# Rows of queries and self keys picked by 0/1 matrices on TensorE, long keys' parts stored once and spread by the sync engine

**Profiler page.** How to read it: one execution, slowest core, us unless ns; L and a number is a source line. 1 busy time by engine, 2 the same in 40 slices (tenths; PEclk the granted TensorE clock), 3 DMA queues, 4 the chain that set the end, 5 groups by cost and what they waited for, 6 DMA issues and landing times.

```text
span 805.2 us, 15227 instructions; the slowest of 8 cores (795.5 to 805.2 us)
## 1 busy us (share of the span) xinstructions
PE 640.3 (80%) x5980; PEld 272.0 (34%) x5980; DVE 509.0 (63%) x976; ACT 450.7 (56%) x599; POOL 178.5 (22%) x359
## 2 busy tenths in 40 slices
PE   4768419899997979942799989998999698988982
PEld 2424202333353323330333333443334344332321
DVE  3536109787875755422775778858887577888814
ACT  2264400578774727830035767776687476765680
POOL 3526521014012510020011045107201320000000
PEclk9568555699999859985559999999899899997896
DMA  5749880325073510073040023392208420000000
GB/s 138 189 139 173 185 94 1 106 88 125 2 104 61 160 42 2 2 106 56 0 120 1 8 75 124 51 164 84 80 2 112 80 62 1 2 2 7 1 2 7
DMA packets 35726, 55.50 MB, mean 69 GB/s; under 512 B 2386, under 2 KB 29396, under 8 KB 35526
## 3 DMA queue, kind: packets, MB, share of 16 engines
q0 software_dynamic: 5440, 29.84, 19.9%
q1 hardware_dynamic: 29928, 23.75, 11.9%
q10 hardware_dynamic: 288, 0.95, 0.4%
HBM read 33.17 MB, written 20.54 MB: 67 GB/s over the span
## 4 chain that ended last, share of the span: by engine, by line
PE 54%; DVE 16%; DMA 14%; ACT 8%; issue 5%; SPq 1%; POOL 1%; ACTq 0%; POOLq 0%; DVEq 0%
PE out_bank L1022 19%; PE work L1072 11%; DVE part_max L1340 11%; PE score L1004 9%; DMA q_parts<-q_part 5%; DMA qx<-q_parts 4%; ACT probs L1186 3%; DMA k_parts<-k_part 3%; PE work L1052 2%; PE work L1047 2%; ACT qx L1205 2%; PE work L1086 2%; DMA ctx_n<-in_ctx_dram 1%; PE work L1148 1%; PE work L1141 1%
## 5 line engine op out<-in xcount | busy, mean ns | idle before, releaser
L1340 DVE TENSOR_REDUCE part_max<-work 128x1 f32<-128x512 f32 x576 | 361.9, 682 | 141.9 <-PE work L1072 138.0
L1186 ACT ACTIVATE probs<-score 128x1024 f32<-128x1024 f32 (+1 forms) x344 | 333.8, 1023 | 89.0 <-PE score L1004 82.1
L1072 PE MATMUL work<-kx,qx 54*128 54x512 bf16 (+2 forms) x896 | 210.3, 371 | 77.4 <-DMA qx<-q_parts 45.2
L1022 PE MATMUL out_bank<-probs,vx 128*9 128x256 f32 (+1 forms) x2752 | 202.7, 410 | 11.3 <-ACT probs L1186 6.7
L1004 PE MATMUL score<-qx,kx 54*128 54x256 bf16 (+1 forms) x1376 | 143.0, 297 | 10.3 <-ACT probs L1186 6.4
L1072 PEld LDWEIGHTS work<-kx,qx 54*128 54x128 bf16 x896 | 55.5, 97 | 230.0 <-DVE part_max L1340 76.6
L1022 PEld LDWEIGHTS out_bank<-probs,vx 128*9 128x9 f32 (+1 forms) x2752 | 60.6, 93 | 97.7 <-issue 61.0
L1004 PEld LDWEIGHTS score<-qx,kx 54*128 54x128 bf16 (+1 forms) x1376 | 64.6, 102 | 71.1 <-ACT probs L1186 30.1
L1205 ACT CAST qx<-work 3x512 bf16<-3x512 f32 x80 | 45.8, 573 | 74.5 <-PE work L1100 73.1
L1564 POOL CAST max_part<-neg_max 128x8 bf16<-128x8 f32 x40 | 7.9, 197 | 312.5 <-DVE neg_max L1350 243.4
L1343 DVE TENSOR_REDUCE neg_max<-work 128x2 f32<-128x512 f32 x64 | 42.0, 689 | 46.5 <-PE work L1072 45.1
(11 more groups left out here) (134 smaller groups left out, 518.1 us busy)
## 6 DMA issues: line engine op xcount, KB each, us to landing
kx<-k_parts POOLq DMA_DIRECT2D x12, 1200.8 KB, 17.2
k_parts<-k_part POOLq DMA_DIRECT2D x6, 1200.8 KB, 9.0
k_parts<-k_part POOLq DMA_DIRECT2D x6, 800.5 KB, 7.2
ctx_n<-in_ctxT_dram SPq DMA_DIRECT2D x5, 800.5 KB, 11.2
qx<-q_parts SPq DMA_DIRECT2D x20, 192.0 KB, 3.9
k_parts<-k_part POOLq DMA_DIRECT2D x6, 400.2 KB, 6.5
q_parts<-q_part SPq DMA_DIRECT2D x10, 192.0 KB, 2.4
w_rest<-in_w_rest_dram SPq DMA_DIRECT2D x2, 930.0 KB, 9.2
```

Of the source, the lines that this page charges most:

```text
L1022: last = nc.tensor.matmul(out_bank[HEAD_SUMS * h4:HEAD_SUMS * h4 + VW, :], vx[k, j.b][0:m, tl, 4 * quad + h4, :], probs[0:m, slot, a, pair ...
L1072: return nc.tensor.matmul(o_, qx[j.b][half, pair, 128 * i:128 * i + 128], kx[k, j.b][half, pair, at:at + n], start=j.p != CAUSAL, stop=sto ...
L1186: nc.scalar.activation(probs[0:m, n % PROB_SLOTS, :, :, :], score[n % 2][0:m], ACT.Exp).then_inc(probs_ready.sem, 1)
L1340: nc.vector.tensor_reduce(part_max[:, slot, h4, i, c:c + 1], s[:], AX_X, ALU.max).then_inc(free, 1)
```

**Timings so far.**

- median of 3 runs: 807.39 us (802.8 to 808.32)
- profiled execution: 807.02 us, span 805.2 us on the slowest core (795.5 to 805.2)
- granted TensorE clock, mean by core: 0.822 to 0.835
- TensorE (PE) busy: 640.3 us (80%), 5980 matmuls
- VectorE (DVE) busy: 509.0 us (63%)
- ScalarE (ACT) busy: 450.7 us (56%)
- GpSimd (POOL) busy: 178.5 us (22%)
- DMA: 55.50 MB in 35726 packets, mean 69 GB/s
- chain that ended last: PE 54%, DVE 16%, DMA 14%, ACT 8%, issue 5%

**Computes.**

```python
x = L0(x, ctx)   # self attention, LN, cross attention on ctx, LN, FF, LN
x = L1(x, ctx)   # LN, causal self attention, LN, cross attention on ctx, LN, FF
x = L2(x, ctx, mask)  # cross attention, scores * m - (1 - m) * 1e10, LN
x = L3(x, ctx)   # linear attention with elu feature maps, LN

# every attention of L0, L1, L2:
scores = einsum("bhqd,bhkd->bhqk", Q, K) / sqrt(8)
out = einsum("bhqk,bhkd->bhqd", softmax(scores), V)
```

**Modification.** Query rows and self key rows are no longer sent through DRAM. A constant 0/1 matrix per head pair and part (`pick_q`, `pick_k`, built in the setup from the identity) multiplies the part on TensorE, three matmuls of 256 columns summed in PSUM for each pair, two pairs (one quad) per bank. ScalarE (queries, `qr`) or VectorE (self keys, `kr`) writes the bank to `qx` or `kx` with a bias column that holds the rows of ones; the rows of the maxima come out as zero, so their memsets on GpSimd go. Long keys are stored once per part (three stores instead of six copies in three DMAs), each part is read back as soon as it is stored, in 2 DMAs per row block (12 per job), and all of it is issued by the sync engine and not by GpSimd. The order of the parts in the rows changes with it. A wait for the first quad's rows replaces that for all rows. The sums of job (0, 1) are kept in the memory of `phi`, the mask's load moves behind the first layer, and PLAN is made anew with the new tasks and times (LATER 5 to 1).

```diff
-K_PART = [0, 0, 0, 1, 2, 1]
-Q_PART = [1, 2, 0, 0, 0, 1]
+K_PART = [0, 0, 0, 1, 1, 2]
+Q_PART = [2, 0, 1, 0, 1, 0]
...
+def sums_home(j):
+    return "phi" if j.p == CAUSAL or j == Job(0, B - 1) else "quad_out"
...
-LATER = 5
+LATER = 1
...
-        add("qstore", j, after=[("qsplit", j)])
-        add("qspread", j, after=[("qstore", j)])
+        made = [("qsplit", j)]
+        for quad in range(NQUAD):
+            made = [add("qr", j, quad, after=made)]
...
-        kp_d = {(k, b): nc.dram_tensor(f"k_parts{k}{b}", [len(K_PART), D, KEYS[k]], BF16).ap() for k in KEYS for b in range(B)}
-        qp_d = {(k, b): nc.dram_tensor(f"q_parts{k}{b}", [len(Q_PART), D, SQ], BF16).ap() for k in KEYS for b in range(B)}
+        kp_d = [nc.dram_tensor(f"k_parts{b}", [3, D, SK], BF16).ap() for b in range(B)]
...
+        pick_q = sb("pick_q", [128, NPAIR, 3, 2, HALF], BF16)
+        pick_k = sb("pick_k", [128, NPAIR, 3, 2, HALF], BF16)
...
 @block.sync
+                elif name == "kstore":
+                    c = task[2]
+                    wait_key_part(sp, j, c)
+                    sp.dma_start(kp_d[j.b][c], k_part[k][:, c, :]).then_inc(k_stored[c].sem, 16)
+                elif name == "kspread":
+                    c = task[2]
+                    if c == 0 and same_kind_before(j) is not None:
+                        wait_last_use(sp, same_kind_before(j))
+                        apart(sp)
+                    wait_apart(sp, k_stored[c].sem, k_stored[c].at(j))
+                    for r in [r for r in range(len(K_PART)) if K_PART[r] == c]:
+                        for a in range(2):
+                            at = HALF * a + PART_ROWS + DK * r
+                            sp.dma_start(kx[k, j.b][at:at + DK, :, :], by_head(kp_d[j.b][c], a)).then_inc(k_spread[j.b].sem, 16)
...
 @block.tensor
+                elif name in ("qr", "kr"):
+                    quad = task[2]
+                    if name == "qr":
+                        pe.wait_ge(q_split.sem, q_split.at((j, "part2")))
+                        pick, src = pick_q, q_part
+                    else:
+                        pe.wait_ge(k_split[k].sem, k_split[k].at((j, "part2", 0)))
+                        pick, src = pick_k, k_part[k]
+                    for x in range(2):
+                        for c in range(3):
+                            last = nc.tensor.matmul(banks[0][:, SQ * x:SQ * x + SQ], pick[:, 2 * quad + x, c, :, :], src[:, c, :],
+                                                    start=c == 0, stop=c == 2)
+                    last.then_inc(full[0], 1)
...
 @block.scalar
+                elif name == "qr":
+                    quad = task[2]
+                    ring.wait_ready(act, fill)
+                    if quad == 0 and j.p:
+                        wait_last_use(act, before(j))
+                    nc.scalar.activation(qx[j.b][:, 2 * quad:2 * quad + 2, :].rearrange("p h n -> p (h n)"), bank[:], ACT.Identity,
+                                         bias=ones_q[:, 0:1]).then_inc(q_rows.sem, 1)
...
 @block.vector
+                elif name == "kr":
+                    quad = task[2]
+                    ring.wait_ready(dve, fill)
+                    nc.vector.tensor_scalar(kx[k, b][:, 2 * quad:2 * quad + 2, :].rearrange("p h n -> p (h n)"), bank[:], ones_k[:, 0:1],
+                                            None, ALU.add).then_inc(k_rows.sem, 1)
...
 @block.gpsimd
-                elif name == "kstore" and k == CROSS:
-                    wait_key_part(pool, j, task[2])
-                    store_part(nc.gpsimd, kp_d[k, b], k_part[k], task[2], K_BLOCKS, KEYS[k], k_stored[k])
-                elif name == "kspread" and k == CROSS:
-                    wait_apart(pool, k_stored[k].sem, k_stored[k].at(j))
-                    for a in range(2):
-                        nc.gpsimd.dma_start(kx[k, b][HALF * a + PART_ROWS:HALF * a + ALL_ROWS, :, :], by_head(kp_d[k, b], a))\
-                            .then_inc(k_spread[k][b].sem, 16)
```

More of the change, by code:

```diff
@@ L24 @@
 AX_X = mybir.AxisListType.X
+XY = mybir.AxisListType.XY
 CORES = 8
@@ L163, in stages @@
         return [("sp", 5 * DMA_ISSUE), ("dma", 4.0)]
+    if name == "load_mask":
+        return [("sp", DMA_ISSUE), ("dma", DMA_LATENCY)]
     if name == "load_ctxn":
@@ L176, in stages @@
     if name == "kstore":
[L177 to L181, removed]
+        return [("sp", DMA_ISSUE), ("dma", 3.5)]
+    if name == "kspread":
+        return [("sp", 2 * DMA_ISSUE * K_PART.count(t[2])), ("dma", 5.0)]
+    if name == "qr":
+        return [("pe", 0.75), ("act", 0.62)]
+    if name == "kr":
+        return [("pe", 0.75), ("dve", 0.7)]
     if name == "mx":
@@ L289, in gives @@
     name, j = t[0], t[1]
-    if name == "qstore":
+    if name == "qr" and t[2] == NQUAD - 1:
         return ["q_full"]
-    if name == "kstore" and t[2] == 2:
+    if name == "kr" and t[2] == NQUAD - 1 or name == "kstore" and t[2] == 2:
         return ["k_full%d" % kind(j)]
@@ L298, in gives @@
     if name == "tsu1":
-        return ["phi" if j.p == CAUSAL else "quad_out"]
+        return [sums_home(j)]
     if name == "op":
@@ L347, in prepare_keys @@
             if label == "rest":
-                done_part = [add("kstore", j, 0, after=parts)]
+                done_part = [add("kstore", j, 0, after=parts)] if kind(j) == CROSS else []
             part = []
@@ L352, in prepare_keys @@
             parts = part
-            if label in ("part1", "part2"):
+            if label in ("part1", "part2") and kind(j) == CROSS:
                 done_part = [add("kstore", j, int(label[4]), after=parts + done_part)]
-        add("kspread", j, after=[("kstore", j, 2)] + ([last_scores(old)] if old else []))
+        if kind(j) == CROSS:
+            for c in range(3):
+                add("kspread", j, c, after=[("kstore", j, c)] + ([("kspread", j, c - 1)] if c else []) + ([last_scores(old)] if old else []))
+        else:
+            made = parts + ([last_scores(old)] if old else [])
+            for quad in range(NQUAD):
+                made = [add("kr", j, quad, after=made)]
         last = last + ([("qc", old, NQUAD - 1)] if old else [])
@@ L371, in make_plan @@
         add("qsplit", j, after=[("qproj", j)])
-        add("qstore", j, after=[("qsplit", j)])
-        add("qspread", j, after=[("qstore", j)])
-        if same_kind_before(j) is None:
-            add("clear", j, after=[("load_x", Job(0, j.b))] + ([("kspread", Job(0, B - 1))] if kind(j) == CROSS else []))
+        made = [("qsplit", j)]
+        for quad in range(NQUAD):
+            made = [add("qr", j, quad, after=made)]
+        if j.p == FIRST_CROSS.p:
+            add("clear", j, after=[("load_x", Job(0, B - 1))])
         if kind(j) == SELF:
@@ L427, in ready_time, with rows_made @@
         return max(time, free["pe"]) if engine == "pe" else time
+    def rows_made(j, quad):
+        return [("qr", j, quad)] + ([("kspread", j, 2), ("clear", Job(FIRST_CROSS.p, j.b))] if kind(j) == CROSS else [("kr", j, quad)])
     def more_maxima(k):
-        ok = [j for j in jobs if kind(j) == k and max_left[j] and ("qspread", j) in done and ("kspread", j) in done
-              and all(("clear", x) in done for x in jobs if kind(x) == k and x.b == j.b and same_kind_before(x) is None)]
+        ok = [j for j in jobs if kind(j) == k and max_left[j] and all(x in done for x in rows_made(j, max_left[j][0]))]
         if not ok or len(max_quads[k]) >= 2 and ("mt",) + max_quads[k][-2] not in done:
             return
-        at = {j: max(done[("qspread", j)], done[("kspread", j)], free["pe"]) for j in ok}
+        at = {j: max([free["pe"]] + [done[x] for x in rows_made(j, max_left[j][0])]) for j in ok}
         soonest = min(at.values())
@@ L438, in more_maxima @@
         quad = max_left[j].pop(0)
-        after = [("qspread", j), ("kspread", j)] + [("mt",) + q for q in max_quads[k][-2:-1]]
+        after = rows_made(j, quad) + [("mt",) + q for q in max_quads[k][-2:-1]]
         for pair in (2 * quad, 2 * quad + 1):
@@ L454, in more_scores @@
                 ok = [j for j in ok if kind(j) != k or j in begun]
+        begun = {sums_home(j) for j in jobs if 0 < len(exp_left[j]) < NQUAD}
+        ok = [j for j in ok if len(exp_left[j]) < NQUAD or sums_home(j) not in begun]
         if not ok:
@@ L457, in more_scores @@
         near = [j for j in jobs if kind(j) == SELF and j.p and len(exp_left[j]) == NQUAD and j not in ok
-                and done.get(("qspread", j), 1e9) <= free["pe"] + 2]
-        if near and all(kind(j) == CROSS and len(exp_left[j]) < NQUAD for j in ok) and free["pe"] < done[("qspread", near[0])] + EXP_HOLD:
+                and done.get(("qr", j, 0), 1e9) <= free["pe"] + 2]
+        if near and all(kind(j) == CROSS and len(exp_left[j]) < NQUAD for j in ok) and free["pe"] < done[("qr", near[0], 0)] + EXP_HOLD:
             return
@@ L714, in build @@
         setup_pool, setup_dve, setup_act = sem("setup_pool"), sem("setup_dve"), sem("setup_act")
```

(92 more changed lines are left out.)

69 lines of the change are left out of this document (26 added, 43 removed).

**Effect.** The kernel now needs 2.0% more time.

The changed kernel takes 824.02 us (median of 4 runs, 820.95 to 830.1) against 807.86 us before (4 runs, 802.8 to 810.31): 1.0196 times as long, 95% interval 1.0115 to 1.0276. It is slower by 2.0% (1.2 to 2.8% by the interval), though it moves fewer bytes and TensorE stands idle for less.

What follows compares the result with a forecast made beforehand. It took small query and key copies, slowed by sharing DMA engines with the long keys' spreads, to hold the kernel. 807 - 48 (copies) + 18 (added matmuls) - 10 (clock) = 767 us, 8 in 10 between 737 and 796 us.

Steps and rivals of the forecast that it cites:

- the queries' trip through DRAM: Where both batches meet at a layer's end: uncovered copies of new queries hold everything for 24.20 us and 22.13 us.
- the 40 us that were forecast: Whole kernel: net gain from 807 us to 767 us, after savings of 48 and 10 us and a cost of 18.
- 36 us of these stops: Query copies at 93.80 us and 347.86 us: 18 us of the 24 and 18 us of the 22 won.
- the long keys' stores hold the kernel for 8 us less: Store of the long keys' parts at 43.49 us: six copies become three, saving 8 of its 15 us.
- the 4 us for the first layer's own trip: First layer: 4 us more saved on its own trip, counted within the 48 us.
- the added matmuls cost 18 us: 56 fills on TensorE: 32 of them, 37 us, fall after 120 us; half, 18 us, should cost time.
- 64 were said: TensorE: 56 fills of six matmuls, 1.15 us per fill, 64 us of work together.
- a filled gap keeps the clock up: Filled TensorE gaps keep the granted clock from falling to 0.54, worth perhaps 10 us.
- The way to the other side: 64 us of matmuls and twelve queued spread issues per batch give back 48 us: near 820 us; slower by over 1%: 0.05.

**Why the prediction was wrong.**

It said 767 us, faster; the kernel takes 824 us. The main cause is the way in which the long keys are now read back: twelve DMAs of only 8 partitions per job on the sync engine's queue. They keep about half of the DMA engines' time unused (share mostly 0.4 to 0.6 while they run alone, 0.9 before), and the context loads and key stores behind them in the queue land late. With the long keys stored in six copies and read back by two DMAs of 48 partitions again, behind the last store, and all other work as in the changed kernel, the kernel took 784.4 us. With the bytes, the number of DMAs and the queue held equal, 16 partitions per DMA took 789.9 us and 8 took 816.3 us.

That the queries' trip through DRAM stopped TensorE where both batches meet a layer's end was right, and the stops were removed: TensorE's 45.2 us of waits for the query rows are gone, and the step from 345 to 376 us, where it had worked 8.26 us, now has 25.26 us of work. With the wide spread put back the kernel was 22 us faster than the kernel before, though not the 40 us that were forecast; where the other 18 us went was not traced.

The forecast counted 36 us of these stops as won in full, and this was the step that failed. It assumed that nothing else would stop TensorE in their place. The sum had no term for a transfer that waits behind the spreads, although the new code puts the context loads, the stores and the mask's load in one queue with them. TensorE waited 31.6 us for the context (2.6 before), once for 21.3 us ahead of the second batch's keys. The scores of the second layer on the long keys began at 116.2 us, where they had begun at 118.1 us; with the wide spread put back they began at 96.0 us.

That the long keys' stores hold the kernel for 8 us less because they shrink from six copies to three was wrong where it counts. The median store did land in 2.8 us (6.5 to 9.0 before), but one that the kernel waited for took 15.5 us, issued behind six spreads, and another 22.2 us, behind six spreads and a context load. Bytes were not what set the time: 36.96 MB took 824 us and, with the wide spread, 44.33 MB took 784 us. The six copies were read back 48 partitions at a time; the three were read back 8 at a time. Of the 4 us for the first layer's own trip nothing is clear: its first scores began at 27.3 us, at 27.0 us before.

That the added matmuls cost 18 us was borne out as far as the runs show it: doing them all twice, 336 more, added 20 us. The busy time of the first 336 came to 58 us, where 64 were said.

That a filled gap keeps the clock up was right in kind. From 80 to 120 us the granted clock was 0.71 for 0.54; over the span that of the slowest core was 0.848 for 0.823. Its worth of 10 us was not measured by itself. While TensorE stood for 21 us, from 76 to 96 us, the granted clock was 0.50, the 1.2 GHz level. It was 0.86 from 96 to 117 us, with TensorE at work for 18.75 us, and 0.61 from 117 to 143 us, with 17.85 us of work in 26.

The way to the other side that the prediction named, twelve spread issues per batch in the sync engine's single queue and a time near 820 us, was close in its time. It had the queue right and the rest not. It took it that the order of twelve issues delays the long keys and that TensorE pays for all 64 us of its matmuls: twelve issues per job with 16 partitions, 0.43 us each, gave 789.9 us, and a second set of the matmuls cost 20 us. It said nothing of the shape of the DMAs. A slower kernel was given 5 chances in 100, far too few: the diff showed both the shape and the queue. That the time came out near 820 us is in part luck.

The Trainium skill, in "DMA: Bandwidth & Descriptors", section "Why a DMA increments its semaphore by 16 and not by 1", says that a DMA is split over the largest number of engines up to 16 that divides the slowest dimension of both its sides. By that rule an 8-partition spread has half of the engines, and the traces agree: mostly 0.4 to 0.6 of the engines' time with 8 partitions, 0.7 and more with 16 or 48. That section of the Trainium skill also says that from GpSimd such a DMA takes consecutive engines from a cursor that moves on with each; the trace of the narrow spreads issued by GpSimd agrees, with a share of mostly 0.7 to 0.9.

Left open: why the narrow spreads issued by GpSimd gave 806.5 us and not the 784 us of the wide ones; how much of the 26 us between 8 and 16 partitions is the longer issue (0.69 us for 0.43 us each) and not the unused engines; and what the mask's late load costs, where 814.3 us with it early can't be told from 824 us.

**What to carry to other kernels.**

Before counting saved bytes as saved time, look at how many partitions each new DMA writes and at what stands behind it in its queue: here 8 instead of 16 partitions per DMA cost 26 us at equal bytes. When a change removes a stop, follow the in-order engine to the next thing that it waits for, and put that transfer into the sum; a stop of 24 us came back as one of 21 us, 20 us earlier. Storing a value several times can be the cheaper layout, if it lets the read be wide: here 7.4 MB more were moved and the kernel was 40 us faster.

**What the runs showed of the hardware that was not expected.**

- DMAs of 8 partitions on the sync queue ran at mostly 0.4 to 0.6 of the 16 engines' time and 90 to 120 GB/s; of 16 partitions, same bytes and count as with 8, at 0.7 to 0.9. The rate fell by less than the share: 118 GB/s at a share of 0.52 from 62 to 70 us in the changed kernel, 135 GB/s at 1.03 from 72 to 86 us with the wide spread.
- The same 8-partition DMAs issued by GpSimd ran at mostly 0.7 to 0.9; from 56 to 72 us, with parts of stores and a context load among them, the rate was 139 GB/s.
- The sync engine took 0.69 us to issue a spread of 8 partitions and 0.43 us for one of 16 of the same size.
- An 800 KB load took a median of 5.6 us when the wide spreads were issued behind it (66.80 and 67.25 us) and 18.5 us in the changed kernel, where narrow spreads stood ahead of it; with 16 partitions in those, 9.8 us.
- A second set of 336 matmuls of 256 columns right behind the first added 33 us of busy time, 99 ns each, and 20 us to the kernel.
